# First self-attention: row sums over the diagonal block from unmasked exponentials, one mask product, values without their ones column

## The edit

The upper mask, its set-up and its products go. `diag` holds only the lower product. The sums of a diagonal key tile are taken by `ones_v` from the unmasked exponentials, over the queries from the start of the tile's half to the end of the diagonal block in one matmul, in place of one matmul over the masked upper block and another over the queries ahead of it. The lower block is multiplied with the sixteen value columns alone, without the ones column, so that its matmul writes sixteen rows of a slot. Queries behind the block are weighed as before. For each head the columns that stream through TensorE stay 640; the matmuls stay three for the first block of a half, and go from four to three for the second and third and from three to two for the fourth. The order is now sums, diagonal block, remainder.

```diff
--- before.py
+++ after.py
@@ -352,12 +352,11 @@
         ident16 = st.sb("ident16", [P, P], BF16)
         v = st.sb("v", [P, ST, HC, SLOT])
         ones_v = st.sb("ones_v", [P, SLOT])
-        upper = st.sb("upper", [P, P])
         negmax = st.sb("negmax", [P, ST, HC, 1])
         half = st.sb("half", [P, 2, ST // 2, HC, 1])
         nm_row = st.sb("nm_row", [P, ST, HC, SR], BF16)
         pt = st.sb("pt", [P, 4, 2, 512])
-        diag = st.sb("diag", [P, 4, 2, 2, P])
+        diag = st.sb("diag", [P, 4, 2, P])
         oT = st.sb("oT", [P, 512])
         recip = st.sb("recip", [P, 4, HC])
         later = st.sb("later", [P, 4, HC])
@@ -427,11 +426,9 @@
                 pool.memset(nm_row[:], 0.0)
                 pool.memset(qm[:], 0.0)
                 pool.tensor_copy(ident16[:], c.ident[:])
-                pool.memset(upper[:], 1.0)
                 pool.drain()
                 pool.memset(v[:, :, :, ROW:ROW + 1], 1.0)
                 pool.memset(ones_v[:, ROW:ROW + 1], 1.0)
-                pool.tensor_tensor(upper[:], upper[:], c.lower[:], ALU.subtract)
                 pool.drain()
                 pool.wait_ge(s["c_in"], C_IN)
                 pool.tensor_copy(place16[:].rearrange("p a r -> p (a r)"), place)
@@ -579,16 +576,15 @@
                             if not causal_after or j < 0:
                                 own = [(vv, src, 0, 512)]
                             else:
-                                own = [(vv, diag[:, u % 4, 0, e, :], j * P, (j + 1) * P),
-                                       (ones_v[:], diag[:, u % 4, 1, e, :], j * P, (j + 1) * P)]
-                                if j > 0:
-                                    own.append((ones_v[:], src[:, 0:j * P], 0, j * P))
+                                own = [(ones_v[:], src[:, 0:(j + 1) * P], 0, (j + 1) * P),
+                                       (vv[:, 0:DH], diag[:, u % 4, e, :], j * P, (j + 1) * P)]
                                 if j < 3:
                                     own.append((vv, src[:, (j + 1) * P:512], (j + 1) * P, 512))
                             parts.append(own)
                         for q, four in enumerate(zip(*parts)):
                             for hd, (lhs, rhs, a, z) in enumerate(four):
-                                last = pe.matmul(ps[SLOT * hd:SLOT * hd + SLOT, 4 + qh, a:z], lhs, rhs, start=(kt == 0 and q == 0),
+                                rows_out = slice(SLOT * hd, SLOT * hd + lhs.shape[1])
+                                last = pe.matmul(ps[rows_out, 4 + qh, a:z], lhs, rhs, start=(kt == 0 and q == 0),
                                                  stop=(kt == last_kt), skip_group_check=True)
                         last.then_inc(s["pv"], 2)
 
@@ -802,11 +798,9 @@
                             dve.wait_ge(s["ex"], it * NU2 + (n + 1))
                             if n >= 4:
                                 dve.wait_ge(s["pv"], it * NU2 + (n - 3))
-                            for z, mask in enumerate((c.lower, upper)):
-                                mk = mask[:].rearrange("p (a n) -> p a n", a=1).broadcast_to([P, 2, P])
-                                last = dve.tensor_tensor(diag[:, n % 4, z, :, :], pt[:, n % 4, :, j * P:(j + 1) * P],
-                                                         mk, ALU.mult)
-                            last.then_inc(s["dg"], 1)
+                            mk = c.lower[:].rearrange("p (a n) -> p a n", a=1).broadcast_to([P, 2, P])
+                            dve.tensor_tensor(diag[:, n % 4, :, :], pt[:, n % 4, :, j * P:(j + 1) * P],
+                                              mk, ALU.mult).then_inc(s["dg"], 1)
                         if n == NU2 // LH + 1:
                             finish(0)
                         if not final and n - 1 in AT:
```

## The program it belongs to

```python
def _L0_attn_ref(x, w_q, w_k, w_v, w_o):
...
    q = _apply_rope(q, cos, sin)
    k = _apply_rope(k, cos, sin)
    scores = jnp.einsum('bqhd,bkhd->bhqk', q, k) / math.sqrt(d)
    coefs = jax.nn.softmax(scores, axis=-1)
    causal = jnp.tril(jnp.ones((S, S), dtype=bool))
    coefs = jnp.where(causal[None, None], coefs, 0.0)
    out = jnp.einsum('bhqk,bkhd->bqhd', coefs, v).reshape(B, S, H)
    return out @ w_o.T
...
x = x + _L0_attn_ref(_layernorm(x, axis=-1), L0_attn_w_q, L0_attn_w_k, L0_attn_w_v, L0_attn_w_o)
```

## Where the time went without the edit

| | before |
|---|---|
| median of 3 executions | 6565.43 us (6559.13 to 6568.4) |
| profiled execution, its own time | 6568.09 us |
| its span in the trace | 6566.1 us |
| mean granted TensorE clock | 0.914 |
| PE (TensorE) busy | 5090.8 us, 78% |
| DVE (VectorE) busy | 3653.6 us, 56% |
| ACT (ScalarE) busy | 2103.5 us, 32% |
| POOL (GpSimd) busy | 1022.0 us, 16% |

### One profiled run, no edit

How to read it: one execution, slowest core, us unless ns; L and a number is a source line. 1 busy time by engine, 2 the same in 40 slices (tenths; PEclk the granted TensorE clock), 3 DMA queues, 4 the chain that set the end, 5 groups by cost and what they waited for, 6 DMA issues and landing times. The chain is left out here.

```text
span 6566.1 us, 71755 instructions
## 1 busy us (share of the span) xinstructions
PE 5090.8 (78%) x24104; PEld 3020.3 (46%) x24104; DVE 3653.6 (56%) x6113; ACT 2103.5 (32%) x3083; POOL 1022.0 (16%) x762
## 2 busy tenths in 40 slices
PE   6888777856784387678867888878778999887999
PEld 2333332223452233235656677656665333344665
DVE  5766748833336739854555556555563666553112
ACT  3444448910621310032222212222211555531111
POOL 2010100012001124352201111111111111032001
PEclk8999989978987699899989999989988999998999
DMA  1000000031000000000000000000000000001320
GB/s 37 7 4 8 4 7 1 0 121 52 3 9 16 24 18 0 4 8 35 0 11 5 1 5 5 5 5 5 5 12 13 5 5 5 4 9 68 105 90 18
DMA packets 79884, 120.75 MB, mean 18 GB/s; under 512 B 13310, under 2 KB 61770, under 8 KB 78344
## 3 DMA queue, kind: packets, MB, share of 16 engines
q1 hardware_dynamic: 75016, 108.86, 5.0%
q0 software_dynamic: 4608, 8.44, 0.4%
HBM read 101.77 MB, written 19.66 MB: 18 GB/s over the span
## 5 line engine op out<-in xcount | busy, mean ns | idle before, releaser
L1158 PE MATMUL l0x_rho<-l0x_z,l0x_sel 128*77 128x512 f32 x616 | 302.8, 616 | 76.3 <-DVE l0x_z L1122 67.4
L1093 ACT ACTIVATE l0x_h<-l0x_feT,l0x_txb 128x1024 f32 x308 | 329.1, 1138 | 23.5 <-DVE l0x_z L1122 23.3
L693 ACT ACTIVATE l3x_s_pt<-l3x_s_ps 128x1024 f32<-128x1024 f32 x256 | 247.3, 1023 | 102.0 <-PE l3x_s_ps L559 101.9
L2939 PE MATMUL l3a_p_ps<-l3a_wsb,xT 128*128 128x512 f32 x512 | 241.6, 636 | 47.8 <-issue 39.6
L693 ACT ACTIVATE l0a_pt<-l0a_ps 128x1024 f32<-128x1024 f32 x192 | 185.2, 1023 | 168.8 <-PE l0a_ps L559 168.8
L3150 POOL TENSOR_TENSOR l3a_i_Lm<-l3a_i_LT,l3a_masks 128x512 f32<-128x512 f32 x96 | 125.1, 1303 | 723.3 <-PE l3a_i_ps L3072 368.6
L2408 DVE TENSOR_TENSOR_SCAN l2a_r_M<-l2a_r_dl,l2a_r_kv 128x1024 f32<-128x1024 f32 x64 | 213.7, 3339 | 5.8
L1158 PEld LDWEIGHTS l0x_rho<-l0x_z,l0x_sel 128*77 128x77 f32 x616 | 79.7, 149 | 298.2 <-DVE l0x_z L1122 207.8
L1122 DVE SCALAR_TENSOR_TENSOR l0x_z<-l0x_h,l0x_w_col,l0x_z 128x1024 f32<-128x1024 f32 x154 | 197.9, 1285 | 12.2 <-issue 0.9
L762 DVE TENSOR_REDUCE l3x_s_half<-l3x_s_ps 128x1 f32<-128x512 f32 x256 | 164.2, 686 | 60.7 <-PE l3x_s_ps L609 60.0
L762 DVE TENSOR_REDUCE l0a_half<-l0a_ps 128x1 f32<-128x512 f32 x256 | 162.3, 684 | 49.2 <-PE l0a_ps L609 49.2
(11 more groups left out here) (873 smaller groups left out, 11988.8 us busy)
## 6 DMA issues: line engine op xcount, KB each, us to landing
l0f_w<-in_l0f_W SPq DMA_DIRECT2D x16, 512.0 KB, 8.7
l3f_w<-in_l3f_g SPq DMA_DIRECT2D x8, 1024.0 KB, 5.0
l3f_w<-in_l3f_u SPq DMA_DIRECT2D x8, 1024.0 KB, 7.2
l3f_w<-in_l3f_d SPq DMA_DIRECT2D x8, 1024.0 KB, 5.9
l3a_wsb<-in_l3a_w SPq DMA_DIRECT2D x9, 512.0 KB, 3.7
l0a_w<-in_l0a_wqk SPq DMA_DIRECT2D x8, 512.0 KB, 3.3
l0f_e_xr<-rows_in SPq DMA_DIRECT2D x5, 512.0 KB, 4.7
rows_out<-l0f_e_er SPq DMA_DIRECT2D x5, 512.0 KB, 3.2
```

The source lines that it names most:

```text
L693: act.activation(pt[:, n % 4, :, :], ps[:, 2 * (n % 2):2 * (n % 2) + 2, :], ACT.Exp, scale=DH ** -0.5).then_inc(s["ex"], 1)
L1093: last = act.activation(h[:, t % 2, k, :], feT[:, k, bass.ds(bi * S, S)], ACT.Tanh, bias=txb[:, k, bass.ds(bi * S2 + t, 1)])
L1158: last = pe.matmul(rho[0:S2, hf, :], sel[:, S2 - 1 - t:2 * S2 - 1 - t], z[:, t % 2, hf * 512:(hf + 1) * 512], start=(t == 0), stop=(t == S ...
L2939: last = pe.matmul(ps[:, t % 4, :], c.xT[:, k, t * P:(t + 1) * P], w_sb[:, k, :], start=(k == 0), stop=(k == KC - 1))
```

## Forecast, written ahead of the run

VectorE was taken to pace the diagonal units. Near 11 us from eight passes of the first query half and 15 us from seven of the second gave 26 to 27 us, so 6538 us, range 6522 to 6556.

## On the chip

Run time stayed within half a per cent, down by 0.43%.

The changed kernel takes 6538.24 us, the median of seven executions (6529.38 to 6551.35); the kernel before, run beside it, takes 6568.4 us (6559.13 to 6576.25). The ratio is 0.9957 with a 95% interval of 0.9946 to 0.9968: it is 0.43% faster, by about 28 to 30 us.

The account below looks back on a forecast made before the run.

Parts of the forecast that it names:

- VectorE, not TensorE, sets the pace at the diagonal units: Diagonal units: VectorE sets the pace though TensorE has the larger busy share; one of two mask products goes.
- only half of VectorE's relief counts in the first half: First query half: of 0.67 us taken from VectorE in each of four rounds, only half was counted.
- a loop through scores and exponential takes over once VectorE has slack: First-half rounds: reduction, scores, exponential, mask product and reduction then set the pace, so half of 0.67 us counts.
- The sum of the first half: First query half: 1.3 to 1.6 us a pass, with about 0.3 us after the last round; near 11 us in eight.
- the products stretched by GpSimd's work are the dear ones: Second query half: two upper products in the chain ahead of TensorE's weighing hold VectorE 1.29 and about 0.35 us.
- 0.3 us for the last units: Second query half: an estimated 0.3 us for the last units, within the 2.1 us a pass.
- 0.2 us for an earlier rotation: Second query half: an estimated 0.2 us for an earlier rotation, within the 2.1 us a pass.
- the forecast took seven passes to be alike: Second query half: seven passes overlap with the next one and save 2.1 us each, 15 us together.
- The last pass, put at nothing: Second query half: only the seven passes that overlap with a next one were counted, for 15 us.
- a shorter idle time might spare TensorE the slow matmuls: Second-half weighing: shorter TensorE idle time may prevent the slower matmuls behind it, 0.66 us a group, for more gain.
- The way to slower: 64 weighings: sixteen-row matmuls not four abreast, 0.66 us groups up to fourfold; 6580 us with a third on path; slower 0.04.

## Looking back

### Why the prediction was right, and where it was too small

The prediction said 6538 us, faster by 26 to 27 us, with 11 us from the first query half and 15 us from the second; the kernel took 6538.24 us, against 6568.4 us for the kernel before. The main cause is the one it named: the upper mask product of the diagonal units is off VectorE's part of the path. With an unread second product put back on VectorE, and all else as changed, the time returns to 6568.95 us (ratio to before 1.0003, interval 0.9994 to 1.0013), and the sublayer's last output copy comes 29.0 us later than in the changed kernel, nearly the whole 29.9 us of the gain. With the old matmuls put back and one mask product, the time stays at 6539.92 us.

Below, a unit is one key tile with one pair of heads, and a round is two units, an even and an odd one. Each pass copies its output once in each query half, and times are given up to its first copy and between its two copies.

- **That VectorE, not TensorE, sets the pace at the diagonal units** was right in this sense: VectorE's products lie on the chain that sets it, although TensorE is busy for 78% of the program and VectorE for 56%. TensorE has 384 matmuls fewer after the change, and putting the old ones back cost about 1 us of the 30.
- **That only half of VectorE's relief counts in the first half** was right. Of 0.67 us a round, 0.33 us shortened it (3.93 to 3.60 us), and a wait of 0.44 us for the exponential took the place of the rest. The reason given, that a loop through scores and exponential takes over once VectorE has slack, was a little off: that loop closed the round before the change too, with VectorE idle for 0.11 us in it, and only the even unit's products are part of it. The place of the work decides: a second product behind the even units alone gave rounds of 3.94 us, behind the odd units alone of 3.63 us. What made the loop readable beforehand was that the even unit's product began right as the first exponential ended, though no idle time was listed there.
- **The sum of the first half** was too small: 1.3 to 1.6 us a pass were reckoned, and 11 us in all, which is 1.4 us a pass. In passes whose clock is alike, the stretch up to the first copy went from about 56.1 to 54.45 us, 1.7 us: 0.33 us in each of three rounds and 0.68 us from the last even unit's product to the copy (15.65 to 14.97 us), where no further exponential of a diagonal unit follows and the relief of both units counts. Eight such passes make 13.5 us.
- **That the products stretched by GpSimd's work are the dear ones** was right. Two second products put back in units 26 and 27 alone, in the second query half, 0.33 us of VectorE each where GpSimd is still, cost 1.6 to 1.8 us in each pass with like clock, and 0.04 us in the last pass, where GpSimd does nothing. Between the copies the change saved 2.1 to 2.45 us in the four passes whose clock is alike (46.7 to 47.0 us before, 44.5 after), against the 2.1 that were forecast. In one pass read closely, 1.89 us of this are TensorE's shorter idle time ahead of the weighing of units 26 and 27 (6.62 to 4.73 us); the forecast had 1.64 us for these products, and no run measures its estimates of 0.3 us for the last units and 0.2 us for an earlier rotation by themselves. In three passes the change saved 0.8 us only (45.35 us before), since TensorE's clock had stayed full there before the change; the forecast took seven passes to be alike. The last pass, put at nothing, saved 0.9 us (25.59 to 24.68 us).
- **That a shorter idle time might spare TensorE the slow matmuls** did not come about: after 4.73 us of idle time in place of 6.62 a group of eight still took 0.65 us, and the granted clock was 0.56 from 359.0 to 362.4. The slow stretch became shorter, not absent: before, the clock was 0.50 from 370.7 to 375.6.
- **The way to slower**, sixteen-row matmuls that no longer run four heads abreast, did not happen: a group of eight of them takes 0.40 us at the full clock, as the 32-row groups do. The Trainium skill (TensorEngine Tiling (Array Packing), Theoretical Speedup) gives a small dimension of up to 32 a fourfold tiling, with up to four times the speed, and the trace agrees that 16 fare as 32: 0.40 us for 16 columns and 0.40 to 0.43 us for 32.

So the saving was 30 us in the trace, not 27: 17.3 us in the stretches up to the first copies and 12.6 us between the copies. The clock shifted both shares. Some 3.5 us of the 17.3 come from four passes of the kernel before in which the clock fell late in that stretch (56.9 to 57.3 us), and three passes between the copies saved 1.3 to 1.6 us less each than the others. At a like clock an estimate from these rows is 13.5 us and 17 us (seven times 2.3 us and 0.9 us), so each half was forecast some 2 us too small. That the predicted time fits to 0.3 us is luck: the saving was larger than forecast by 3 us, and the kernel before, in more executions, has a median 3 us above the one that the sum started from (6568.4 against 6565.43 us).

### What to carry to other kernels

Price a removed instruction by its place in the loop, not by its length: a mask product of 0.33 us on VectorE was worth 0.33 us a round behind the even unit, 0.03 us behind the odd one, and two of them together 1.6 to 1.8 us where GpSimd's work stretched the chain. Read from the timeline which operation begins right as another engine's ends, even if no idle time is listed: here that showed the loop that closed the round, while VectorE had only 0.11 us to spare and looked fully busy. And where an engine with a lower busy share paces a stage, look for work that it does only to prepare operands: here the sums could be taken from data that were there already.

### What the runs showed of the hardware

VectorE's mask products took 0.42 us alone and 1.26 to 1.37 us beside GpSimd's additions and subtractions, in steps of 1.19 to 1.29 us, near the steps of 1.16 to 1.31 us in which GpSimd's own operations follow each other. The Trainium skill (SBUF — State Buffer, Who interferes with whom) says that VectorE and GpSimd share a pair of ports under an exclusive lock, and that a VectorE instruction with two inputs from SBUF contends with a GpSimd instruction that reads SBUF. The trace agrees: both inputs of the product lie in SBUF, GpSimd's operations read SBUF, and the steps of the two engines are about equal. No run here took GpSimd's work away by itself; the last pass, in which it is absent and each product of the second half takes 0.42 to 0.43 us, is the evidence.

Unexpected was that the granted clock of TensorE moves the time of a pass by more than 1 us, and not alike in each pass. At the turn between the query halves TensorE stands idle for 2.83 us in both kernels. Windows over the 3.5 us behind that idle time show two passes of the kernel before, and one after (the column behind the five engines is the granted clock, 1.00 at full speed):

```profile
331.50:335.00 3.50, 3.41 (x15) 2.21 (x16) 0.55 (x1) 0.60 (x1) 0.00 (x0) 0.53 0.00 0
435.40:438.90 3.50, 3.42 (x27) 2.46 (x28) 0.54 (x1) 1.76 (x3) 0.00 (x0) 1.00 0.00 0
```

```profile
321.50:325.00 3.50, 3.44 (x16) 2.18 (x17) 0.53 (x1) 0.65 (x2) 0.00 (x0) 0.58 0.00 0
```

The first matmuls behind the idle time tell the same, 1.50 us for three at about half the full clock (1.2 of 2.4 GHz) and 0.83 us at the full one, in the kernel before and with the same idle time ahead of them:

```profile
331.59 1.50 PE L511 MATMUL l0a_ps<-l0a_part,l0a_place 128*115 128x512 bf16 x3 [2.83 <-DVE l0a_nm_row L751]
...
435.48 0.83 PE L511 MATMUL l0a_ps<-l0a_part,l0a_place 128*115 128x512 bf16 x3 [2.83 <-DVE l0a_nm_row L751]
```

In the kernel before the clock stayed full there in three of eight passes, and the stretch between the copies was 45.35 us in place of 46.7 to 47.0; behind two of those passes, and behind two others, the clock fell some 30 us after the second copy, and the stretch up to the next first copy was 56.9 to 57.3 us in place of 56.1. In the changed kernel the clock fell in every pass at the turn (0.55 to 0.58 in such windows) and in none in that later place. What the turn costs can be seen in a run of the changed kernel that had an unread mask product added in the first query half and the second half left as it was: 42.9 to 43.1 us where the clock stayed full (passes 1, 2 and 5), 44.7 to 44.8 in three passes where it fell, and 46.0 us in one where it read 0.53 from 720.7 to 725.7. So passes in which the clock fell at this turn took 1.3 to 1.9 us longer in most cases, behind the same idle time as passes in which it did not, and stretches should be compared at a like clock: 45.35 against 43.0 us at the full clock, and 46.7 to 47.0 against 44.55 us where it fell, both give a saving of 2.1 to 2.45 us. In the run with the second product put back in all diagonal units the clock stayed full at five of eight turns. What decides at which turns the clock falls stays open.
